# Moving the later stages' weights and activations to one place within 1024 bytes

## The chip, the core and the metric

The kernel runs on one NeuronCore of a Trainium2 chip. The metric is the device time of one execution in microseconds (us). Five engines with their own instruction streams work side by side and wait for one another by semaphores: TensorE (PE; its weight loads are listed apart as PEld), VectorE (DVE), ScalarE (ACT), GpSimd (POOL) and SyncE (SP), which issues most DMAs. The on-chip memory, SBUF, has 128 partitions; a tensor there has one address that holds for all partitions, and the addresses below are bytes within a partition.

## The reference

Inputs are x (4 batches of 1024 rows by 1024 columns), a context of the same shape, two gates and the weights of one transformer layer. Two blocks follow one another, each behind a layer norm and a gate:

```
x = x + tanh(g_xattn) * cross(layernorm(x), ctx)        # cross: both sides rounded to fp8 blocks, then x_q @ ctx_q.T per batch
x = x + tanh(g_ffn) * ffn(layernorm(x))

ffn(h): scores = h @ w_router; the 128 best rows of each batch are selected (512 rows in all)
        h1 = rms_norm(rows) ; q, k, v = h1 @ wq + bq, h1 @ wk + bk, h1 @ wv + bv   # 16 heads, 8 key heads of 128
        rotary on q and k; causal attention over the 512 rows; x1 = rows + attention @ wo
        mlp = (silu(h2 @ w_gate) * (h2 @ w_up)) @ w_down      # h2 = rms_norm(x1), 4096 wide
        the gated result is scattered back over the selected rows
```

## The kernel before

Four stages run one after another, and every matrix product in them is float32 work on TensorE in the fp32r type: each operand is split into a rounded part ("hi", "top") and the remainder ("lo", "rest"), and three matmuls stand for one product: hi by hi, hi by lo, lo by hi. Such a matmul loads 128 columns of a stationary operand (an LDWEIGHTS on PEld, 512 bytes per partition) and then streams 512 columns of a moving operand past it (2048 bytes per partition) into a PSUM bank.

1. **Cross attention** (`gated_cross_attention`, matmuls at L917). 32 tiles of 128 rows. The activations `a_hi`, `a_lo` are stationary and the context in `w_hi`, `w_lo` is moving; 48 matmuls a tile, broken by transposes of the next tile (L820, L830).
2. **Choosing rows** (`choose_rows`). The rows of highest score are found, gathered, normalised and transposed into `h_hi`, `h_lo`. Between the transposes PE runs 25 matmuls whose result nobody reads (`fill`, through `keep_clocked`, L95), stationary `c.after`, moving `c.ones`, both bf16.
3. **Attention** (`attention`). For each of 8 key heads four runs of 24 projection matmuls (L1464): a block of weights in `w_top`, `w_rest` stationary, `h_hi`, `h_lo` moving. Between them lie scores (L1478 to L1481), transposes of the probabilities (L1488) and their product with v (L1499). PE waits at L1488 for DVE, which normalises the probabilities.
4. **Output projection and MLP** (`output_and_mlp`, all at L1804). Runs of 24 matmuls into `ps_a`, `ps_b` or `ps_d`, weights stationary, moving `o_hi`, `o_lo` or `h_hi`, `h_lo`. By the loops there are 16 such runs for the projection, 64 for gate and up, and 32 for down.

The weights of stages 3 and 4 come through `WeightStream`: SP loads a 1 MB block into one of two `w_staged` slots, ACT rounds it into `w_top` (L967), POOL subtracts into `w_rest` (L971). A slot holds for each of 8 k-blocks 256 columns, so that a stationary operand begins at a multiple of 512 bytes behind the start of its tensor. A moving operand of stages 3 and 4 begins at a multiple of 2048 bytes behind the start of its tensor.

SBUF tensors are laid out one behind the other in the order of the code. The tensors made in `late_buffers` lie over `w_hi0` and `w_lo0` of stage 1, whose last use is over when the first of them is written. The constants of stage 2 are then given up again, and the keys and values of stage 3 and the rows of stage 4 lie in their place (the "hole"). Worked out from the sizes, the tensors that PE reads begin at these distances behind a multiple of 1024 bytes:

| tensors | stage and part | before |
|---|---|---|
| `a_hi`, `a_lo` | 1, stationary (and +512 for every second k-block) | 672 |
| `w_hi`, `w_lo` | 1, moving | 672 |
| `w_top`, `w_rest` | 3 and 4, stationary (704, and 192 for the second half) | 704 |
| `h_hi`, `h_lo`, `o_hi`, `o_lo` | 3 and 4, moving | 512 |
| `q_hi`, `q_lo`, `v_lo` | 3, stationary | 512 |
| `k_hi`, `k_lo` | 3, moving | 256 |
| `v_hi` | 3, stationary | 256 |
| `pt_hi`, `pt_lo` | 3, moving | 512 |

`to_line` puts in 32 bytes where an address is not a multiple of 64.

Of the kernel before, what the change touches and what calls it, by code (L numbers as in the profile page):

```python
# [11 lines left out]
BF16 = mybir.dt.bfloat16  # L12
# [5 lines left out]
P = 128  # L18
K_SEL = 128
# [72 lines left out]
def keep_clocked(pe, out, left, right, n):  # L92

    for _ in range(n):
        pe.matmul(out, left, right, start=True, stop=True)  # L95
# [10 lines left out]
def next_address(nc):  # L106
    return -(-(SBUF_TOP - nc.sbuf_bytes_remaining) // STEP) * STEP


def bytes_left(nc):  # L110
    return SBUF_TOP - next_address(nc)


def to_line(nc, sb, name):


    if next_address(nc) % LINE:
        sb(name, [P, STEP // 4])


def late_buffers(nc, ctx, g):


    B, T, D = g.x.shape
    NT, LAST = T // P, B - 1
    c = g.choose = Shared()

    def sem(name):
        return ctx.enter_context(nc.semaphore("choose_" + name))

    with ExitStack() as st:
        def sb(name, shape, dt=F32):
            return st.enter_context(nc.sbuf_tensor(name, shape, dt))

        to_line(nc, sb, "to_line0")
        top = bytes_left(nc)
        g.weights = WeightStream(nc, st, ctx, D // P, 2 * P)
        g.causal = sb("causal", [P, P], BF16)
        g.idx = sb("idx", [P, B], U32)
        g.row_gate = sb("row_gate", [P, B])  # L140
        g.row_facts = sb("row_facts", [P, B, 3])
        g.columns = sb("columns", [P, N_COLUMNS])
        g.pos_row = sb("pos_row", [P, B * K_SEL])
        g.freq_col = sb("freq_col", [P, 1])
        to_line(nc, sb, "to_line1")
        kept = bytes_left(nc)
        c.ones = sb("ones_c", [P, T // 2], BF16)
        c.after = sb("after", [P, P], BF16)
        c.place = sb("place", [P, K_SEL])
        c.batch_first = sb("batch_first", [P, B])  # L150
        c.facts = sb("facts", [P, FACTS, B * NT], BF16)
        c.rest = [sb(f"rest{i}", [P, N_FACTS, B * NT]) for i in range(2)]
        c.one_hot = [sb(f"one_hot{i}", [P, NT, K_SEL], BF16) for i in range(2)]
        c.rank = sb("rank", [P, B, NT])
        g.ranks = sb("ranks", [P, B, NT, 5])
        c.chosen = sb("chosen", [P, B, NT], BF16)
        c.place_at = sb("place_at", [P, B, NT])
        c.pos = sb("pos", [P, B])
        c.found = sb("found", [P, B, N_FACTS])
        c.half_neg = sb("half_neg_c", [P, 1])  # L160
        c.column_rows = sb("column_rows", [P, P])
        c.ln1 = sb("ln1", [P, D])
        to_line(nc, sb, "to_line2")
        end = bytes_left(nc)
    g.kept_bytes, g.hole_bytes = top - kept, kept - end

    c.S = {n: sem(n) for n in """consts consts_in facts_set pieces_ready ranked chosen placed place_at hot located pos_found idx_found row_found
        known_var known_inv compared compared_pool counted tied pos_spread tanh_half gate centred normed turned hi_kept lo_kept turned_columns""".split()}
    c.gathered = [sem(f"gathered{b}") for b in range(B)]
# [816 lines left out]
def choose_rows(nc, g):  # L986

    B, T, D = g.x.shape
# [3 lines left out]
    c = g.choose  # L992
# [4 lines left out]
    with ExitStack() as st:  # L997
# [3 lines left out]
        def ps(name, shape, dt=F32):  # L1001
            return st.enter_context(nc.psum_tensor(name, shape, dt))
# [14 lines left out]
        ps_place = ps("ps_place", [P, 512])  # L1017
# [13 lines left out]
        with nc.Block() as block:  # L1031
            @block.sync
            def _(sp):
                sp.wait_ge(U.S["base_ready"], TILES)
                sp.dma_start(g.out_rows[(TILES - 1) * P:TILES * P, :], U.x1[:, :]).then_inc(U.base_stored[(TILES - 1) % 2], 16)
                for i in range(2):
                    sp.wait_ge(U.base_stored[i], 16 * TILES // 2)
                sp.wait_ge(S["known_inv"], 1)
                for done in g.retired:
                    sp.sem_clear(done)  # L1040
# [114 lines left out]
            @block.tensor  # L1155
            def _(pe):
                def spread_places(first, end):
                    for b in range(first, end):
                        pe.wait_ge(S["pos_found"], b + 1)
                        pe.transpose(ps_pos[:, b * K_SEL:(b + 1) * K_SEL], c.pos[:, b:b + 1].broadcast_to([P, K_SEL]), g.ident[:, :]).then_inc(S["pos_spread"], 1)  # L1160

                def turn(part):
                    b, first, end = PARTS[part]
                    pe.wait_ge(S["normed"], part + 1)
                    if b >= 2:
                        pe.wait_ge(S["lo_kept"], b - 1)
                    for k in range(first, end):
                        last = pe.transpose(ps_h[b % 2][:, k * P:(k + 1) * P], normed[b % 2][:, k * P:(k + 1) * P], g.ident[:, :])
                    last.then_inc(S["turned"], 1)

                def fill(n):
                    keep_clocked(pe, ps_place[:, :], c.after[:, :], c.ones[:, :], n)

                spread_places(0, LAST)
                pe.transpose(ps_col[:, :N_COLUMNS], c.column_rows[:N_COLUMNS, :], g.ident[:N_COLUMNS, :N_COLUMNS]).then_inc(S["turned_columns"], 1)
                place_rows(pe, g, LAST, ps_place)
                locate_rows(pe, g, LAST, ps_facts, 10)
                for part in range(2):
                    turn(part)
                spread_places(LAST, B)  # L1180
                pe.wait_ge(S["place_at"], B)
                for part in range(2, len(PARTS)):
                    fill(FILL[part - 2])
                    turn(part)
                fill(FILL[-1])


# [694 lines left out]
def gated_mixture_block(nc, x, ctx_2048, g_xattn, g_ffn, w_router, wq, bq, wk, bk, wv, bv, wo, w_gate, w_up, w_down, ln1_w, ln2_w, freq, hidden, out):  # L1882
    with ExitStack() as ctx:
        def sb(name, shape, dt=F32):
            return ctx.enter_context(nc.sbuf_tensor(name, shape, dt))

        B, T, D = x.shape
        g = Shared()
        g.x, g.ctx, g.g_xattn, g.g_ffn, g.w_router, g.hidden, g.out = x, ctx_2048, g_xattn, g_ffn, w_router, hidden, out
        g.wq, g.bq, g.wk, g.bk, g.wv, g.bv, g.wo = wq, bq, wk, bk, wv, bv, wo  # L1890
        g.w_gate, g.w_up, g.w_down, g.ln1_w, g.ln2_w, g.freq = w_gate, w_up, w_down, ln1_w, ln2_w, freq
        g.out_rows = out.rearrange("b t d -> (b t) d")
        g.ident, g.ident_b = sb("ident", [P, P]), sb("ident_b", [P, P], BF16)
        g.gates = sb("gates", [P, 2])
        g.token_facts = sb("token_facts", [P, N_FACTS, B * T // P])
        g.NT = T // P
        g.before = sb("before", [P, P], BF16)
        g.LAST = B - 1
        g.retired = []
        g.shared_row = sb("shared_row", [P, D])  # L1900
        late_buffers(nc, ctx, g)
        gated_cross_attention(nc, ctx, g)

        to_line(nc, sb, "to_line3")
        sb("kept", [P, g.kept_bytes // 4])
        with ExitStack() as hole:
            g.in_hole = [[hole.enter_context(nc.sbuf_tensor(f"{n}{i}", [P, B * K_SEL], F32R)) for i in range(2)] for n in ("k_hi", "k_lo", "v_hi")]
        with ExitStack() as hole:
            g.rows_in_hole = [hole.enter_context(nc.sbuf_tensor(f"row_{j}", [P, D], F32)) for j in range(3)]
            g.ones_in_hole = hole.enter_context(nc.sbuf_tensor("ones_t", [P, P], F32))  # L1910
        sb("hole", [P, g.hole_bytes // 4])
        to_line(nc, sb, "to_line4")
        g.h_hi, g.h_lo = [sb(n, [P, D // P, B * K_SEL], F32R) for n in ("h_hi", "h_lo")]
        g.sin, g.cos = [g.shared_row[:, i * B * K_SEL:(i + 1) * B * K_SEL] for i in range(2)]
        choose_rows(nc, g)
        to_line(nc, sb, "to_line5")
        g.o_hi, g.o_lo = [sb(n, [P, wq.shape[1] // P, B * K_SEL], F32R) for n in ("o_hi", "o_lo")]
        attention(nc, g)
        output_and_mlp(nc, g)
# [30 lines left out]
```

## Time and profile before

| | us |
|---|---|
| median of 3 runs | 1486.55 |
| lowest, highest | 1486.27, 1488.45 |
| the profiled execution: its own time | 1487.87 |
| its span, from the first to the last instruction | 1486.2 |
| PE busy | 1352.7 (91%) |
| DVE, ACT, POOL busy | 957.6, 719.8, 659.0 |

The profiled execution lies 1.32 us above the median, and 1.67 us of its time lie around its span. A matmul's duration in the trace is longer than the distance to the next one's start, since the next begins while it drains; so rates are read from starts: the difference of two start times over the number of matmuls between them, called the spacing below. Starts are printed to 0.01 us, so that a spacing over 30 matmuls is good to about 0.3 ns.

### The profile page before, as it was taken

What the parts mean: (1) busy time and instruction counts of PE and PEld (TensorE: products, weight loads), DVE (VectorE), ACT (ScalarE), POOL (GpSimd) and SP (SyncE); (2) the same over time, 40 slices, a digit from 0 to 9 for tenths busy, and PEclk for the clock granted to TensorE, in tenths of its full rate; (3) what the DMA queues carried; (4) which work ended last, traced back from release to release, by engine and by line L of the source; (5) the groups of instructions that cost most, each with busy time, mean ns of one, the idle gap of its engine ahead of it and who ended that gap; (6) DMA issues with size and microseconds to landing.
All of it is one profiled execution on the core that took longest, in us unless ns stands there. A gap on an engine that the chain in (4) does not pass through costs nothing. (4 is left out here: it accounts for less than half of the span.)

```text
span 1486.2 us, 19514 instructions
## 1 busy us (share of the span) xinstructions
PE 1352.7 (91%) x6487; PEld 1102.9 (74%) x6487; DVE 957.6 (64%) x1419; ACT 719.8 (48%) x1382; POOL 659.0 (44%) x458
## 2 busy tenths in 40 slices
PE   1299999999998289999999899999999999999997
PEld 0188777778876267777777678888888888888886
DVE  7889999999886777777777442466553265155412
ACT  5889999999775644444433242332231222222210
POOL 3457777677652532222222243334344344343442
PEclk9999999999999699999999999999999999999999
DMA  5657666765452322121111343243333433333331
GB/s 200 210 187 246 245 241 244 254 227 185 156 169 87 114 72 73 54 63 55 55 55 43 114 138 89 57 113 85 100 98 85 112 85 95 102 85 107 90 85 57
DMA packets 179711, 183.28 MB, mean 123 GB/s; under 512 B 6040, under 2 KB 153536, under 8 KB 179648
## 3 DMA queue, kind: packets, MB, share of 16 engines
q1 hardware_dynamic: 177344, 174.11, 37.8%
q0 software_dynamic: 2304, 8.39, 1.6%
q8 instruction: 32, 0.52, 0.2%
q14 instruction: 31, 0.25, 0.1%
HBM read 146.82 MB, written 35.65 MB: 123 GB/s over the span
## 5 line engine op out<-in xcount | busy, mean ns | idle before, releaser
L971 POOL TENSOR_TENSOR w_rest<-w_staged,w_top 128x2048 fp32r<-128x2048 f32 x70 | 323.7, 4624 | 573.4 <-ACT w_top L967 573.4
L967 ACT ACTIVATE w_top<-w_staged 128x2048 fp32r<-128x2048 f32 x70 | 134.0, 1914 | 235.9 <-PE ps_d L1804 125.5
L917 PE MATMUL ps_o<-w_hi,a_hi 128*128 128x512 f32 x512 | 204.9, 400 | 2.8 <-issue 2.7
L917 PE MATMUL ps_o<-w_hi,a_lo 128*128 128x512 f32 x512 | 205.7, 402 | 0.0
L917 PE MATMUL ps_o<-w_lo,a_hi 128*128 128x512 f32 x512 | 201.5, 394 | 0.0
L1777 DVE TENSOR_TENSOR o_lo<-act_t,o_hi 128x512 f32 x32 | 143.7, 4491 | 36.2 <-ACT o_hi L1721 36.2
L917 PEld LDWEIGHTS ps_o<-w_hi,a_hi 128*128 128x128 f32 x512 | 97.6, 191 | 24.1 <-issue 6.1
L917 PEld LDWEIGHTS ps_o<-w_hi,a_lo 128*128 128x128 f32 x512 | 97.2, 190 | 20.3
L917 PEld LDWEIGHTS ps_o<-w_lo,a_hi 128*128 128x128 f32 x512 | 97.5, 190 | 19.6
L1464 PE MATMUL ps_proj<-h_hi,w_top 128*128 128x512 f32 x256 | 106.4, 416 | 3.8 <-DVE w_rot L1386 3.5
L1784 DVE TENSOR_TENSOR x_t<-x_t,ps_d 128x512 f32 x32 | 22.0, 687 | 134.9 <-PE ps_d L1804 134.9
L1464 PE MATMUL ps_proj<-h_lo,w_top 128*128 128x512 f32 x256 | 102.6, 401 | 0.0
L1464 PE MATMUL ps_proj<-h_hi,w_rest 128*128 128x512 f32 x256 | 102.5, 400 | 0.0
L1804 PE MATMUL ps_a<-h_hi,w_top 128*128 128x512 f32 x256 | 101.1, 395 | 1.1 <-DVE h_lo L1753 1.1
L1804 PE MATMUL ps_b<-h_hi,w_top 128*128 128x512 f32 x256 | 100.9, 394 | 0.0
L1804 PE MATMUL ps_d<-o_hi,w_top 128*128 (+1 forms) x256 | 100.9, 394 | 0.0
L1804 PE MATMUL ps_b<-h_hi,w_rest 128*128 128x512 f32 x256 | 100.4, 392 | 0.0
L1804 PE MATMUL ps_a<-h_hi,w_rest 128*128 128x512 f32 x256 | 100.4, 392 | 0.0
L1804 PE MATMUL ps_d<-o_hi,w_rest 128*128 (+1 forms) x256 | 100.4, 392 | 0.0
L1804 PE MATMUL ps_b<-h_lo,w_top 128*128 128x512 f32 x256 | 99.4, 388 | 0.0
L1804 PE MATMUL ps_a<-h_lo,w_top 128*128 128x512 f32 x256 | 99.3, 388 | 0.0
L1804 PE MATMUL ps_d<-o_lo,w_top 128*128 (+1 forms) x256 | 99.3, 388 | 0.0
(315 smaller groups left out, 3106.8 us busy)
## 6 DMA issues: line engine op xcount, KB each, us to landing
x_ring<-in_x_dram SPq DMA_DIRECT2D x32, 512.0 KB, 5.8
x_ahead<-in_x_dram SPq DMA_DIRECT2D x32, 512.0 KB, 3.3
hidden_dram<-x SPq DMA_DIRECT2D x32, 512.0 KB, 4.8
out_dram<-x SPq DMA_DIRECT2D x32, 512.0 KB, 3.6
w_staged<-in_L_ffn_w_gate_dram SPq DMA_DIRECT2D x32, 512.0 KB, 4.3
w_staged<-in_L_ffn_w_up_dram SPq DMA_DIRECT2D x32, 512.0 KB, 5.5
w_staged<-in_L_ffn_w_down_dram SPq DMA_DIRECT2D x32, 512.0 KB, 4.5
c_ahead<-in_ctx_dram SPq DMA_DIRECT2D x26, 512.0 KB, 5.7
```

The costliest lines, as they stand in the source:

```text
L917: last = pe.matmul(ps_o[i][:, cols], left[i][:, k, :], right[w][:, k, cols], start=n % (3 * KB) == 0, stop=n % (3 * KB) == 3 * KB - 1)
L967: act.activation(self.hi[slot][:, :, :], self.staged[slot][:, :, :], ACT.Copy).then_inc(self.hi_ready, 1)
L971: pool.tensor_tensor(self.lo[slot][:, :, :], self.staged[slot][:, :, :], self.hi[slot][:, :, :].bitcast(F32), ALU.subtract).then_inc(self. ...
L1464: last = pe.matmul(out[:, :], left[:, k, cols], right[:, k, :], start=t == 0, stop=t == 3 * KB - 1)
L1777: dve.tensor_tensor(g.o_lo[:, at, :], act_t[:, :].unsqueeze(1), g.o_hi[:, at, :].bitcast(F32), ALU.subtract).then_inc(S["act_lo"], 1)
L1784: dve.tensor_tensor(here, here, ps_d[h][:, :].unsqueeze(1), ALU.add).then_inc(added[h], 1)
L1804: last = pe.matmul(out[:, :].unsqueeze(1), left[:, k, cols], part[:, bass.ds(at + k, 1), :], start=start and t == 0, stop=stop and t == 3 ...
```

## The change

The small constants that live long now come first, then padding up to 448 bytes behind a multiple of 1024, and then the weight stream. The hole follows at once, so that it begins at 448 as well. In front of `h_hi` the same padding is put in, and all later tensors that PE reads follow from it, since their sizes are multiples of 1024 (`inv_rms` and what is behind it, which PE does not read, lie 64 off). So every row of the table from `w_top` on reads 448 afterwards (`w_top` and `w_rest`: 448, and 960 for the second half); the two of stage 1 stay at 672. All of these places are multiples of 64 bytes before and after. To make room, `c.ones` shrinks from 512 to 128 columns (POOL's memset of it with it), and the 25 fill matmuls take 512 columns of `c.one_hot[0]` as moving operand in its place. On no engine does an instruction come, go or change its place; no semaphore or wait changes.

```diff
+PAGE, IN_PAGE = 1024, 448
+def to_page(nc, sb, name):
+    short = (IN_PAGE - next_address(nc)) % PAGE
+    if short:
+        sb(name, [P, short // 4])
 def late_buffers(nc, ctx, g):
         to_line(nc, sb, "to_line0")
         top = bytes_left(nc)
-        g.weights = WeightStream(nc, st, ctx, D // P, 2 * P)
         g.causal = sb("causal", [P, P], BF16)
...
         g.freq_col = sb("freq_col", [P, 1])
-        to_line(nc, sb, "to_line1")
+        to_page(nc, sb, "to_page0")
+        g.weights = WeightStream(nc, st, ctx, D // P, 2 * P)
         kept = bytes_left(nc)
-        c.ones = sb("ones_c", [P, T // 2], BF16)
+        c.ones = sb("ones_c", [P, P], BF16)
...
                 def fill(n):
-                    keep_clocked(pe, ps_place[:, :], c.after[:, :], c.ones[:, :], n)
+                    keep_clocked(pe, ps_place[:, :].rearrange("p (t k) -> p t k", k=K_SEL), c.after[:, :], c.one_hot[0][:, :4, :], n)
...
         sb("hole", [P, g.hole_bytes // 4])
-        to_line(nc, sb, "to_line4")
+        to_page(nc, sb, "to_page1")
         g.h_hi, g.h_lo = [sb(n, [P, D // P, B * K_SEL], F32R) for n in ("h_hi", "h_lo")]
```

## Rows read from the trace of the kernel before

**Rows 1.** The page: PE's granted clock in 40 slices of the span, in tenths

```profile
PEclk9999999999999699999999999999999999999999
```

**Rows 2.** Busy time by stretch: attention, output projection, MLP (columns in the first line)

```profile
core 0: us, PE busy (x) PEld busy (x) DVE busy (x) ACT busy (x) POOL busy (x), PEclk, DMA share, GB/s
560.00:830.00 270.00, 250.42 (x1276) 207.80 (x1275) 193.35 (x421) 110.42 (x241) 66.23 (x15) 0.96 0.19 54
850.00:958.00 108.00, 106.22 (x511) 87.58 (x510) 33.90 (x29) 33.62 (x38) 40.71 (x11) 1.00 0.40 115
958.00:1474.00 516.00, 515.58 (x2253) 422.70 (x2251) 228.71 (x160) 130.11 (x114) 213.09 (x46) 1.00 0.33 90
```

**Rows 3.** The chain that ended last: start us, us, matmuls that follow one another

```profile
853.39 5.49 PE ps_a L1804 x24
...
1122.00 43.95 PE ps_d L1804 x192
```

**Rows 4.** The page, costliest groups: rounding of the weights, and what their engines waited for

```profile
L971 POOL TENSOR_TENSOR w_rest<-w_staged,w_top 128x2048 fp32r<-128x2048 f32 x70 | 323.7, 4624 | 573.4 <-ACT w_top L967 573.4
L967 ACT ACTIVATE w_top<-w_staged 128x2048 fp32r<-128x2048 f32 x70 | 134.0, 1914 | 235.9 <-PE ps_d L1804 125.5
```

**Rows 5.** PE in order of time, stage 1, one unbroken run: start us, us, what

```profile
471.06 0.60 PE L820 MATMUL ps_t<-ident,xq 128*128 128x128 f32 x4
471.41 0.47 PE L917 MATMUL ps_o<-w_hi,a_hi 128*128 128x512 f32 x1
...
473.11 0.39 PE L917 MATMUL ps_o<-w_lo,a_hi 128*128 128x512 f32 x1
...
479.91 0.39 PE L917 MATMUL ps_o<-w_lo,a_hi 128*128 128x512 f32 x1
```

**Rows 6.** The same view: fills at the end of attention, and bf16 fills while choosing rows

```profile
829.47 3.91 PE L95 MATMUL ps_proj<-h_hi 128*128 128x512 f32 x16
...
831.41 0.62 PE L95 MATMUL ps_proj<-h_hi 128*128 128x512 f32 x2
...
833.00 0.39 PE L95 MATMUL ps_proj<-h_hi 128*128 128x512 f32 x1
...
524.83 0.49 PE L1168 MATMUL ps_h<-ident,normed 128*128 128x128 f32 x3
525.16 2.11 PE L95 MATMUL ps_place<-ones_c,after 128*128 128x512 bf16 x9
```

**Rows 7.** Busy time and granted clock (PEclk) around these runs

```profile
471.00:480.00 9.00, 9.00 (x45) 7.53 (x43) 7.21 (x17) 5.99 (x11) 4.08 (x5) 1.00 0.57 177
830.00:833.00 3.00, 3.00 (x15) 2.44 (x13) 2.93 (x7) 1.39 (x6) 2.79 (x1) 1.00 0.00 0
1122.00:1165.00 43.00, 43.00 (x190) 35.28 (x189) 10.68 (x10) 8.19 (x5) 18.52 (x4) 1.00 0.33 88
```

**Rows 8.** PE in order of time, one step of attention

```profile
719.16 0.48 PE L1464 MATMUL ps_proj<-h_hi,w_top 128*128 128x512 f32 x1
...
720.87 0.39 PE L1464 MATMUL ps_proj<-h_lo,w_top 128*128 128x512 f32 x1
...
727.33 2.32 PE L1488 MATMUL ps_s<-ident,probs_n 128*128 128x128 f32 x10 [2.41 <-DVE probs_n L1412]
729.30 0.77 PE L1464 MATMUL ps_proj<-h_hi,w_top 128*128 128x512 f32 x1
...
730.73 0.46 PE L1464 MATMUL ps_proj<-h_hi,w_top 128*128 128x512 f32 x1
731.03 0.40 PE L1464 MATMUL ps_proj<-h_lo,w_top 128*128 128x512 f32 x1
...
735.46 0.39 PE L1464 MATMUL ps_proj<-h_hi,w_rest 128*128 128x512 f32 x1
```

**Rows 9.** PE in order of time: another step's transposes, without a lower clock

```profile
616.73 1.31 PE L1488 MATMUL ps_s<-ident,probs_n 128*128 128x128 f32 x10 [2.29 <-DVE probs_n L1412]
617.80 0.48 PE L1464 MATMUL ps_proj<-h_hi,w_top 128*128 128x512 f32 x1
```

## The prediction

> **What bounds the kernel now.** I read three things: where PE is busy, at what pace its matmuls follow one another there, and what the others wait for.
>
> The table of stretches [rows 2] has PE busy for 515.58 of 516 us in the MLP, for 106.22 of 108 us in the output projection and for 250.42 of 270 us in attention; the granted clock is 1.00 in the first two, and full in nearly all slices of the second half of the span [rows 1]. In the MLP ACT rounds weights only when PE gives a slot back, and POOL waits for ACT [rows 4]: the weights are early, and PE sets the pace. So a microsecond that PE saves there is one off the time.
>
> The pace is read in the chain [rows 3]: 24 matmuls take 5.49 us and 192 take 43.95 us, a spacing of 228.9 ns, in all runs at L1804 that are not just starting. The question is whether that is the least that such a matmul takes. It isn't. In stage 1 the matmul has the same shape, type and clock, and in an unbroken run the 30 spacings from 473.11 to 479.91 us make 6.80 us: 226.7 ns [rows 5, 7]. One could blame the stage, so the decisive rows are those of the fills at the end of attention [rows 6, 7]: `h_hi` against itself, in stage 3, at full clock. There the ninth to the sixteenth matmul span 1.59 us over 7 spacings, 227 ns. What the two fast cases share, and the slow one lacks, is in the table of addresses. In stage 1 both operands begin 672 behind a multiple of 1024 (the stationary one 512 more for every second k-block); in the fill both begin at 512. In the products of stages 3 and 4 the stationary operand is at 704 or 192 and the moving one at 512: 192 apart, up to multiples of 512. The distance from a 64-byte line doesn't sort them: 672 is off by 32 and fast, 512 is on it and fast.
>
> So I read the trace thus: the load of the next weights and the stream of the moving operand disturb each other, and by how much hangs on how their addresses stand to each other modulo 512 (or a divisor of it above 64), not on where either lies.
>
> A rule of the Trainium skill speaks against that. In TensorE: Matmul & The Clock Gate, section Step-by-step: what each phase is for, it says that PE has two independent SBUF read ports, one for the moving operand and one for the weight load, and that loading the next weights takes no read bandwidth from the running matmul. By that rule the change would save nothing on L1804, against the 5.9 us below; the rows that differ by 2.2 ns at one shape and clock are against it, and it stands as the first rival.
>
> **The change part by part.** *Products of stage 4.* Afterwards the stationary operand begins at 448 or 960 and the moving one at 448: 0 or 512 apart, which are the two distances that stage 1 has for its even and odd k-blocks, both inside the run of [rows 5]. I take the spacing of that run, 226.7 ns, so 2.24 ns less for each of 112 x 24 = 2688 matmuls: 6.0 us. A run that starts after a pause pays an opening first: its first seven spacings take 1.70 us in stage 1 [rows 5] and 1.71 us with the offsets of now [rows 8], so openings stay what they are, and don't take part in the saving. Stage 4 has about six of them, 6 x 7 x 2.24 ns = 0.1 us. That leaves 5.9 us, all on the path.
>
> *Projections in attention.* Of a run of 24, some 16 matmuls lie behind the opening: 16 x 2.24 = 36 ns. Each step has four runs. One of them lies ahead of the transposes for which PE waits 2.41 us on DVE [rows 8]: what it saves only makes that wait longer. The other three stand between that wait and the scores that start DVE's next normalising, so they count: 8 steps x 3 x 36 ns = 0.86 us, of which I take 0.8, since some stretches run at the lower clock. One more thing is to be seen in [rows 8]: after that wait the 19 spacings from 731.03 to 735.46 us are 233.2 ns, at the same addresses. So the pace at the offsets of now is not one number but at least two that hold themselves up, depending on how the run began. In stage 1 no run of this length stays at anything but 226.7, so I expect the third value to go; that is worth 19 x 6.5 ns = 0.1 us a time and is not in the sum.
>
> *Scores and the product with v.* 24 short matmuls a head, 384 in all, go from 256 apart (or 0, with `v_lo`) to 0. No run of them is long enough to settle, so the trace does not show the effect. Bound: a gain or a loss of 2.24 ns each, 0.9 us either way. I take 0.
>
> *Transposes.* They start every 107 to 110 ns from `xq` at 672 [rows 5] (0.60 us for four, less the last one's 0.28) and from `normed` at 640 alike [rows 6] (0.49 us for three, less 0.27); the moving operand `ident` stays where it is. Cost 0.
>
> *Fills while choosing rows.* 25 bf16 matmuls at 216 ns [rows 6] (2.11 us for nine, less the 0.38 of the last) take another moving operand of the same width. Even at 227 ns they cost 25 x 11 ns = 0.3 us, and they stand where PE would wait for normalised rows anyway. Cost 0; nor is there a gain in the narrower memset of `c.ones`, on POOL while stage 1 runs on PE.
>
> *The others.* DVE, ACT, POOL and the DMAs get operands that lie at multiples of 64 as before. I take 0.
>
> *The granted clock in attention.* In 270 us it is 0.96 on the mean [rows 2], so about 20 us are spent at 1.2 GHz instead of 2.4: it falls where PE has stood still ahead of the transposes. One such episode: the ten transposes take 1.97 us until the next matmul starts [rows 8] instead of 1.07 us [rows 9], and the next three spacings 1.43 us instead of the 0.73 that three of an opening's seven take on the mean: 1.6 us. Not every such wait brings one: that at 616.73 us doesn't. Shorter steps may add or drop one or two; which, the rows don't tell. I take 0 and put 1.6 us either way (3.2 for two) into the range.
>
> **Sum.** 5.9 + 0.8 = 6.7 us. From the profiled execution that is 1487.87 - 6.7 = 1481.2 us; it stands 1.32 us above the median of the runs, from which 1486.55 - 6.7 = 1479.9 us follows. Bounds: 1.6 to 3.2 us of clock and 0.9 of short matmuls give 1477 to 1483.5 for this case alone.
>
> **Rivals.**
> *Nothing changes.* The place of the operands to each other is not what sets 228.9; it is, say, the alternation of two weight tensors or of two loops. For it: the value of 233.2 at unchanged addresses, which says that more than addresses decides. Against it: stage 1 alternates its operands in the same pattern and is fast. It gives 1486.5. (The Trainium skill's rule on the two read ports, cited above, comes to the same time.)
>
> *Slower.* The pace depends on how a run begins, and the new offsets make the wrong one of the values that hold themselves up the usual one. 233.2 ns in place of 228.9 over 2688 matmuls costs 11.6 us, and over the 16 settled matmuls of 24 counted runs of attention 1.7: 1499.8. It decides as soon as the mean spacing at L1804 passes 228.9. For it: that value is there in [rows 8], 448 itself occurs nowhere in the trace of before, and stage 4's long runs keep whatever they fall into. Against it: at distances of 0 and 512 all long runs seen settle at 226.7 to 227.
>
> *Much faster.* With the right place the disturbance goes altogether and a matmul takes 216 ns as the bf16 fills do. 2688 x 12.9 ns is 34.7 us, with 384 settled ones of attention (24 x 16) 5 more: 1446.9. Against it: distances of 0 and 512 are just what stage 1 has, and it shows 226.7; the bf16 load is also half the bytes.
>
> **How the numbers follow.** My forecast has 0.78, nothing 0.11, slower 0.07, much faster 0.04. What a measurement here can tell from no change is about 0.2%, 3.0 us: faster means under 1483.6, slower over 1489.5. Of the forecast 0.03 lies above 1483.6, where lower-clock episodes eat half of the gain. So faster 0.75 + 0.04 = 0.79, same 0.11 + 0.03 = 0.14, slower 0.07. The range goes from 1476.5 to 1486.9: it holds the forecast with its bounds and no change, and leaves out the two far cases.
>
> **What would show it.** In the changed kernel's trace the chain should have 192 matmuls of `ps_d` in 43.5 us and 384 in 87.0, with runs of 24 in 5.44, while stage 1 stays at 226.7. The MLP from its first steady matmul to the transposes at the end shrinks by 5 us. The wait ahead of the transposes in attention stays at 2.4 us or grows by hundredths. I am wrong if L1804 stays at 228.9 (nothing), or shows two paces in different runs, or if the saving at L1804 is there and the time doesn't follow, which would put the loss into attention's clock.

## The result, and the profile after

| | before | after |
|---|---|---|
| median, us (9 runs each) | 1486.49 | 1480.28 |
| lowest, highest, us | 1485.53, 1488.45 | 1478.50, 1485.24 |
| the profiled execution, us | 1487.87 | 1478.67 |
| its span, us | 1486.2 | 1477.0 |

The change makes the kernel faster: the ratio of the times is 0.996, with a 95% interval of 0.9949 to 0.9972. That is 6.2 us between the medians.

The chain that ended last, in the changed kernel (start us, us, matmuls that follow one another):

```profile
849.55 5.44 PE ps_a L1815 x24
...
1115.95 43.52 PE ps_d L1815 x192
...
1377.07 87.05 PE ps_d L1815 x384
```

L1815 is what was L1804. Where [rows 3] have 43.95 us for 192 matmuls there are 43.52: 226.7 ns each instead of 228.9, the spacing of stage 1. The stretches that answer to [rows 2] (attention, output projection, MLP; the last ends at 1464 us here):

```profile
560.00:830.00 270.00, 249.48 (x1280) 206.70 (x1278) 196.23 (x430) 111.56 (x246) 68.96 (x15) 0.97 0.19 53
850.00:958.00 108.00, 106.12 (x514) 88.08 (x513) 35.82 (x33) 37.70 (x41) 41.19 (x12) 1.00 0.36 101
958.00:1464.00 506.00, 506.00 (x2233) 418.74 (x2231) 225.37 (x156) 125.96 (x110) 211.09 (x46) 1.00 0.34 91
```

PE is still busy without a break in the MLP: nothing else became the bound there.

The two profiled executions differ by 9.2 us, more than the medians. From the starts of the first and last matmuls of each stage the difference splits into 5.7 us in stage 4 (631.0 to 625.3), 2.9 us in attention (311.6 to 308.7), 0.5 us up to the last matmul of stage 1, whose code and addresses are the same, 0.3 us in choosing rows, and -0.3 us at the end. How much of the 2.9 us belongs to the change is a question for the experiments.

### The profile page after: what moved, and what is told of

Read it like the earlier page. It is cut to its first block and busy times, and to the rows that moved or that the text cites. A ratio compares the mean times of both kernels' runs of the same rounds, so it can differ in the third digit from the quotient of the medians.

```text
span 1477.0 us, 19514 instructions
## 1 busy us (share of the span) xinstructions
PE 1342.6 (91%) x6487; PEld 1099.2 (74%) x6487; DVE 956.4 (65%) x1419; ACT 718.9 (49%) x1382; POOL 656.7 (44%) x458
## 5 line engine op out<-in xcount | busy, mean ns | idle before, releaser
L1815 PE MATMUL ps_a<-h_hi,w_top 128*128 128x512 f32 x256 | 99.8, 390 | 1.2 <-DVE h_lo L1764 1.2
L1815 PE MATMUL ps_b<-h_hi,w_top 128*128 128x512 f32 x256 | 99.7, 389 | 0.0
L1815 PE MATMUL ps_b<-h_hi,w_rest 128*128 128x512 f32 x256 | 99.6, 389 | 0.0
L1815 PE MATMUL ps_a<-h_hi,w_rest 128*128 128x512 f32 x256 | 99.6, 389 | 0.0
L1815 PE MATMUL ps_a<-h_lo,w_top 128*128 128x512 f32 x256 | 99.6, 389 | 0.0
L1815 PE MATMUL ps_b<-h_lo,w_top 128*128 128x512 f32 x256 | 99.6, 389 | 0.0
L1815 PE MATMUL ps_d<-o_lo,w_top 128*128 (+1 forms) x256 | 99.6, 389 | 0.0
L1815 PE MATMUL ps_d<-o_hi,w_top 128*128 (+1 forms) x256 | 99.6, 389 | 0.0
L1815 PE MATMUL ps_d<-o_hi,w_rest 128*128 (+1 forms) x256 | 99.6, 389 | 0.0
```

The lines of the kernel that those rows point to most:

```text
L1815: last = pe.matmul(out[:, :].unsqueeze(1), left[:, k, cols], part[:, bass.ds(at + k, 1), :], start=start and t == 0, stop=stop and t == 3 ...
```

## The experiments

**Theory A**: the spacing of the fp32r matmuls hangs on the distance between the operands' addresses (stationary minus moving), modulo some power of two; where they lie does not matter. **Rival B**: the place (448 within 1024) matters. **Rival C**: the constants that moved, or the other fill operand, brought part of it. **Rival D**: the alternation of three pairs of tensors in a product sets 228.9, not addresses.

### 1. Only the distance, elsewhere

```diff
         to_line(nc, sb, "to_line4")
+        sb("pad", [P, 192 // 4])
```

This is the kernel before with one line more.

> The kernel before with one line more: 192 bytes of padding ahead of h_hi, so that all moving operands of stages 3 and 4 begin at 704, where the weights are. Nothing else moves; keys and v_hi stay at 256, c.ones and the fills as before. Theory A (the distance between the two operands modulo 512 decides, not where they lie): the chain shows 43.5 us for 192 matmuls of ps_d (226.7 ns each) and the time falls by as much as the whole change brought, 5.5 to 7 us against before. Rival B (448 itself, the place within 1024 bytes, decides): 43.95 us stay, time within 1.5 us of before. Rival C (small constants in front, or the other fill operand, brought part of it): between the two.

Measured: 1480.17 us median, ratio 0.9964 (0.9952 to 0.9976). Its chain:

```profile
1114.88 43.52 PE ps_d L1804 x192
...
1375.99 87.05 PE ps_d L1804 x384
```

So the whole gain is there with one line, the moving operands at 704 instead of 448. B and C fall: neither the value 448 nor the moved constants nor the fills have a share that can be seen.

### 2. The distance by itself

```diff
+                def pace(n, left, right):
+                    pe.transpose(ps_ss[:, :P], g.ident[:, :], g.ident[:, :])
+                    keep_clocked(pe, ps_d[0][:, :], left, right, n)
+                for d in (*range(0, 512, 32), 16, 48, 512, 704, 1024):
+                    pace(48, flat[:, 2048 + d // 4:2176 + d // 4], flat[:, :512])
+                for s in (16, 32, 64, 192, 448):
+                    pace(48, flat[:, 2048 + s // 4:2176 + s // 4], flat[:, s // 4:512 + s // 4])
```

(`flat` is `o_hi` as one row, 512 behind a multiple of 1024; the same groups follow in bf16. This work comes on top of the kernel's.)

> The kernel before, and behind its last instruction groups of 48 fp32r matmuls with a stationary operand d bytes (modulo 512 and more) away from the moving one, both out of o_hi, each group behind one transpose; their result is not read. Order of the groups: 96 to warm up at d = 0; d = 0, 32, 64 ... 480, then 16, 48, 512, 704, 1024; then d = 0 with both operands 16, 32, 64, 192, 448 bytes further on; then the bf16 form at d = 0, 32, 64, 128, 192, 256. Theory A: d = 0, 512, 1024 settle at 226.7 ns, d = 192 and 704 at 228.9 (or 233.2), other distances each at a value of their own between 216 and 234; the groups that move both operands settle at 226.7 whatever the shift; bf16 stays at 216 throughout. Rival B (the place decides): the shifted groups differ among themselves by 2 ns or more. Rival D (the alternation of tensors in the products decides, not addresses): all distances settle at 226.7.

Measured, over the last 24 spacings of each group:

| distance in bytes | 0 | 32 | 64 | 96 | 128 | 160 | 192 | 224 |
|---|---|---|---|---|---|---|---|---|
| spacing, ns | 226.7 | 233.3 | 233.3 | 234.2 | 232.1 | 233.3 | 228.9 | 233.3 |
| and 256 more, ns | 226.7 | 233.3 | 233.3 | 234.2 | 232.1 | 233.3 | 228.9 | 233.3 |

Distances of 512 and 1024 give 226.7, 704 gives 228.9, 16 and 48 give 233.3. With both operands moved on together by 32, 64, 192 or 448 bytes the spacing stays at 226.7; by 16 it is 231.1. In bf16 it is 215.8 at all six distances. Groups of 48 in order of time in this trace (start us, us with the opening): distances 0, 32, 128, 192, 256, both moved by 16, both by 448, and bf16 at 64, of which one record is missing:

```profile
1499.35 11.16 PE L95 MATMUL ps_d<-o_hi 128*128 128x512 f32 x48
...
1510.37 11.44 PE L95 MATMUL ps_d<-o_hi 128*128 128x512 f32 x48
...
1544.35 11.39 PE L95 MATMUL ps_d<-o_hi 128*128 128x512 f32 x48
...
1566.93 11.25 PE L95 MATMUL ps_d<-o_hi 128*128 128x512 f32 x48
...
1589.35 11.18 PE L95 MATMUL ps_d<-o_hi 128*128 128x512 f32 x48
...
1735.16 11.34 PE L95 MATMUL ps_d<-o_hi 128*128 128x512 f32 x48
...
1779.44 11.19 PE L95 MATMUL ps_d<-o_hi 128*128 128x512 f32 x48
...
1811.52 10.52 PE L95 MATMUL ps_d<-o_hi 128*128 128x512 bf16 x47
```

One matmul repeated over and over reproduces both paces of the kernel at their distances, 228.9 at 192 and 226.7 at 0. D falls. The period is 256 bytes, and the kernel before stood at the second-best of the eight distances.

### 3. 256 apart in the kernel

```diff
-def to_page(nc, sb, name):
-    short = (IN_PAGE - next_address(nc)) % PAGE
+def to_page(nc, sb, name, more=0):
+    short = (IN_PAGE + more - next_address(nc)) % PAGE
...
-        to_page(nc, sb, "to_page0")
+        to_page(nc, sb, "to_page0", 256)
```

> The changed kernel with the weights alone 256 bytes further on: weights at 704 modulo 1024, moving operands at 448, 256 apart modulo 512; keys and v_hi go to 704 too. Theory A with modulus 512: L1815 is not at 226.7; it settles at 228.9 or more and the gain of the change is gone or turned into a loss: 1485 to 1498 us. Theory A with modulus 256 or 128: 226.7 ns and 1480.3 us as with the change. Rival B (places near 448 decide, of the moving operand): 1480.3 as well, told apart by the first experiment.

Measured: 1479.53 us, ratio 0.9959 (0.9945 to 0.9972).

```profile
1115.66 43.52 PE ps_d L1815 x192
...
1376.78 87.05 PE ps_d L1815 x384
```

Modulus 256 (or a divisor) holds in the products too. With experiment 2, where 128, 64 and 32 apart are slow, it is 256.

### 4. The other fill operand alone

```diff
-                    keep_clocked(pe, ps_place[:, :], c.after[:, :], c.ones[:, :], n)
+                    keep_clocked(pe, ps_place[:, :].rearrange("p (t k) -> p t k", k=K_SEL), c.after[:, :], c.one_hot[0][:, :4, :], n)
```

> The kernel before with the other moving operand of the 25 bf16 fills alone (one_hot0 instead of ones_c). Theory A: the fills keep 216 ns and the time stays within 1 us of before. Rival C: the fills change their pace or the clock behind them, and the time moves by 1 to 3 us.

Measured: 1486.03 us against 1485.88, ratio 0.9999 (0.9989 to 1.0008); the fills keep their 216 ns. Nothing of the gain comes from here.

### 5. 32 bytes apart in the kernel

```diff
-        to_page(nc, sb, "to_page0")
+        to_page(nc, sb, "to_page0", 32)
```

(with the `more` of experiment 3)

> The changed kernel with the weights alone 32 bytes further on (480 modulo 1024), 32 from the moving operands. By the scan this distance settles at 233.3 ns. Theory A (distance modulo 256): L1815 goes to 233.3, 192 matmuls of ps_d take 44.8 us; stage 4 grows by 2688 x 6.6 ns = 17.7 us over the changed kernel and attention by 24 x 16 x 6.6 ns = 2.5 us, so 1498 to 1501 us, slower than before. Rival E (in the products, where three pairs of tensors alternate, the scan's values don't hold, and a distance other than 192 costs no more than 192 did): 1485 to 1488 us.

Measured: 1499.58 us, ratio 1.009 (1.0074 to 1.0107), slower than before by 13.8 us.

```profile
1128.72 44.80 PE ps_d L1815 x192
...
1397.52 89.61 PE ps_d L1815 x384
```

44.80 us over 192 is 233.3 ns, the scan's value. Rival E of that expectation falls, and the table of experiment 2 can be used to reckon with: between the best and this distance lie 19.3 us of this kernel's time (1480.28 to 1499.58), 17.0 of them in stage 4 of the profiles (625.3 to 642.3).

### 6. How wide the operands are

```diff
+                for cols in (128, 96, 64, 32):
+                    for d in (0, 32, 128, 192):
+                        pe.transpose(ps_ss[:, :P], g.ident[:, :], g.ident[:, :])
+                        keep_clocked(pe, ps_d[0][:cols, :], flat[:, 2048 + d // 4:2048 + d // 4 + cols], flat[:, :512], 48)
+                for wide in (384, 256, 128):
...
```

> The kernel before, and behind its last instruction groups of 48 fp32r matmuls, each group behind one transpose, result not read: after a warm-up of 96, stationary widths of 128, 96, 64 and 32 columns at distances 0, 32, 128, 192 each, moving width 512; then moving widths 384, 256, 128 with 128 stationary columns at the same distances. Theory A (the weight load takes read slots from the moving stream): what lies above the 213.3 ns that 512 columns take at 2.4 GHz shrinks with the stationary width, at distance 0 from 13.4 ns to about 10, 7 and 3.5 ns above, and the extra of distance 32 (6.6 ns) shrinks alike; with narrower moving operands the extra stays the same in ns until the load itself sets the pace. Rival F (a fixed cost of an fp32r matmul, load or not): 226.7 ns at every stationary width.

Measured, mean of the last 24 spacings of a group in ns, at distances 0, 32, 128, 192:

| stationary x moving columns | 0 | 32 | 128 | 192 |
|---|---|---|---|---|
| 128 x 512 | 226.7 | 233.3 | 232.1 | 228.9 |
| 96 x 512 | 230.0 | 228.9 | 231.7 | 233.3 |
| 64 x 512 | 230.0 | 231.7 | 231.1 | 228.3 |
| 32 x 512 | 231.7 | 240.0 | 231.0 | 231.1 |
| 128 x 384 | 173.3 | 173.3 | 175.8 | 173.3 |
| 128 x 256 | 120.0 | 118.3 | 118.5 | 117.8 |
| 128 x 128 | 111.7 | 111.7 | 111.7 | 111.7 |

Rows of that trace, in order: 128, 64 and 32 stationary columns at distance 0, 32 columns at distance 32, and 256 moving columns at 0 and 192:

```profile
1497.97 11.16 PE L95 MATMUL ps_d<-o_hi 128*128 128x512 f32 x48
...
1587.46 11.30 PE L95 MATMUL ps_d<-o_hi 128*64 128x512 f32 x48
...
1632.12 11.37 PE L95 MATMUL ps_d<-o_hi 128*32 128x512 f32 x48
1643.35 11.71 PE L95 MATMUL ps_d<-o_hi 128*32 128x512 f32 x48
...
1711.21 5.99 PE L95 MATMUL ps_d<-o_hi 128*128 128x256 f32 x48
...
1728.66 5.90 PE L95 MATMUL ps_d<-o_hi 128*128 128x256 f32 x48
```

The first row repeats four distances of experiment 2 on another chip, and gives the same four values. Of the expectations neither side is borne out. A narrower weight load is not cheaper: at distance 0 it makes the matmul slower, by 3 to 5 ns, and with 32 columns a distance of 32 costs 8 ns more than 0, where it cost 6.6 at full width. So the picture that the load takes read slots from the stream in proportion to its bytes does not fit; and a fixed cost would not move with the width either. What holds at distance 0 with 128 stationary columns is a line: from 256 to 512 moving columns the spacing grows by 106.7 ns, 0.417 ns a column, and 13.3 ns come on top at 256, 384 and 512. Which distance is best depends on both widths; 0 is best for 128 x 512, the shape of this kernel's products, and not for 128 x 256. What in the engine makes it so stays open.

### 7. The clock in attention

In the profiles the time of attention (from its first projection matmul to the first one of stage 4) goes with the number of stretches at 1.2 GHz within it. All but one in each profile begin between 0.2 us before and 1.4 us after the start of transposes for which PE has waited; the other one, which the changed kernel's profile lacks, lies in the first projections, about 1 us behind a wait of 3.5 us for DVE:

| profile | attention, us | stretches at 1.2 GHz | stage 4, us |
|---|---|---|---|
| before | 311.6 | 7 | 631.0 |
| after | 308.7 | 5 | 625.3 |
| experiment 1 | 310.9 | 7 | 625.4 |
| experiment 3 | 310.9 | 7 | 625.4 |
| experiment 4 (addresses of before) | 311.4 | 7 | 632.6 |
| experiment 5 | 314.4 | 8 | 642.3 |
| experiment 7 | 301.4 | 1 | 625.4 |

(Experiment 4 has one more stretch in stage 4, hence 632.6.) At an equal number, 7, the better distance saves 0.5 to 0.7 us of attention (311.4 and 311.6 to 310.9); the other 2.2 us between the first two profiles go with two stretches fewer. To test that, the last kernel fills the wait in the changed kernel with nine matmuls whose result nobody reads (the added `wait_ge` holds PE until `ps_v`, into which they write, has been worked in):

```diff
                         if not proj:
                             fill(16)
+                        else:
+                            pe.wait_ge(S["v_lo_kept"], n)
+                            keep_clocked(pe, ps_v[:, :], g.h_hi[:, 0, :P], g.h_hi[:, 0, :], 9)
                         turn(head)
```

> The changed kernel with nine more fill matmuls of 2.2 us in all, ahead of the transposes for which PE stands still for 2.4 us in attention (out into ps_v, not read). If the spread of the runs and the part of the profiled difference that L1815 does not explain come from the episodes of lower clock that follow those waits (5 to 7 in a profile, 1.1 to 1.6 us each): few or no episodes between 560 and 830 us in the trace, attention shorter by 5 to 9 us, time 1471 to 1475 us, narrower spread. If the episodes cost nothing that counts: 1480 us, or a little more where the fills run over.

Measured: 1471.03 us, ratio to before 0.9903 (0.9886 to 0.9919), four runs between 1469.91 and 1471.46. Its stretch of attention, its wait at the transposes, and one row of its chain:

```profile
560.00:830.00 270.00, 261.81 (x1376) 217.03 (x1375) 198.72 (x437) 112.81 (x251) 70.08 (x19) 1.00 0.18 51
...
PE ps_s L1499 <- DVE probs_n L1423: 4.0, 8, 1.1
...
1107.18 43.52 PE ps_d L1818 x192
```

The granted clock is 1.00 where it was 0.97, attention is 7.3 us shorter than in the profile of the change, stage 4 is as it was, and the median falls by 9.2 us more. Of the 8.8 us between the two profiled executions, 1.5 lie ahead of the end of stage 1, where nothing was changed, so part of the 9.2 may be scatter.

The steps show where the 7.3 us come from. A waiting step of the changed kernel without a stretch, from its transposes to the next ones, takes as long as such a step of this kernel (first two rows: changed kernel; last two: this one):

```profile
762.87 1.31 PE L1499 MATMUL ps_s<-ident,probs_n 128*128 128x128 f32 x10 [2.51 <-DVE probs_n L1423]
...
779.64 1.25 PE L1499 MATMUL ps_s<-ident,probs_n 128*128 128x128 f32 x10
...
684.18 1.31 PE L1499 MATMUL ps_s<-ident,probs_n 128*128 128x128 f32 x10 [0.50 <-DVE probs_n L1423]
...
700.96 1.25 PE L1499 MATMUL ps_s<-ident,probs_n 128*128 128x128 f32 x10
```

That is 16.77 and 16.78 us. With a stretch the changed kernel's steps take 18.34 to 18.39, so one costs 1.6 us; the one in the first projections costs 0.7 (30.1 us to the first transposes instead of 29.4). Five stretches fewer at 1.6 and one more at 0.7 make 7.3 us: what the fills save is the stretches. The spread of these four runs is 1.6 us, that of the changed kernel's nine 6.7. This version beats both kernels.

## Why the prediction was right, and where it was off

**The pace of the products.** The step from 228.9 to 226.7 ns at L1804, read from stage 1 and from the fills, came out to the digit: the chain shows 43.52 and 87.05 us where 43.5 and 87.0 were expected, and experiments 1, 2 and 5 show that it is the distance that does it. The reading left the modulus at 512 or a divisor above 64; experiments 2 and 3 make it 256. That the load of the next weights and the stream disturb each other was the picture behind it, and it is not shown: experiment 6 fits no form of it that was written down.

**Stage 4.** 5.7 us instead of 5.9. From one L1804 matmul to the next the spacings sum to 5.8 us less. The step that failed is "all on the path": two waits, within the output projection and at its end, take 0.1 us of it back. The chain of the changed kernel there (start us, us, what):

```profile
867.79 5.04 DMA base<-out_dram,idx
872.86 2.42 DVE row L1752
...
878.47 4.81 DVE scaled L1762
...
886.57 0.62 ACT square L1717
887.24 1.95 PE ps_ss L1823 x16
```

PE arrives earlier at the sum of squares and waits for a gathered row that DVE has to work in first; from the last matmul ahead of it to its first one there are 0.46 us instead of 0.38. Ahead of the MLP PE runs seven fill matmuls and waits for `h_lo`; from the last of these to the first product there are 1.56 us instead of 1.53. In the MLP nothing was lost: 529.5 us became 524.5, the 5 us that were forecast.

**Attention.** 0.8 us was expected, and 0.5 to 0.7 is what the profiles with equal numbers of low-clock stretches show. The step that failed is that three of the four runs of a step count: only two do. Half of a step lies between the transposes that don't wait and those that do, and holds two runs; it takes 18.97 us before ([rows 8] have its end, 727.33), 18.98 after and 18.96 with experiment 5's slow pace. PE, POOL and DVE in order of time, first four rows before, last four after:

```profile
708.36 1.25 PE L1488 MATMUL ps_s<-ident,probs_n 128*128 128x128 f32 x10
...
712.60 0.68 DVE L1391 TENSOR_TENSOR turned_qk<-u,w_rot 128x512 f32<-128x512 f32 x1
...
715.83 4.60 POOL L971 TENSOR_TENSOR w_rest<-w_staged,w_top 128x2048 fp32r<-128x2048 f32 x1 [13.42 <-ACT w_top L967]
...
717.69 3.29 DVE L1391 TENSOR_TENSOR turned_qk<-u,w_rot 128x512 f32<-128x512 f32 x1
...
706.58 1.25 PE L1499 MATMUL ps_s<-ident,probs_n 128*128 128x128 f32 x10
...
714.06 4.61 POOL L982 TENSOR_TENSOR w_rest<-w_staged,w_top 128x2048 fp32r<-128x2048 f32 x1 [14.17 <-ACT w_top L978]
...
715.87 3.34 DVE L1402 TENSOR_TENSOR turned_qk<-u,w_rot 128x512 f32<-128x512 f32 x1
...
725.56 1.31 PE L1499 MATMUL ps_s<-ident,probs_n 128*128 128x128 f32 x10 [2.50 <-DVE probs_n L1423]
```

The first run's saving lets DVE start its second rotation earlier, but that rotation takes 3.34 us instead of 3.29 (0.68 elsewhere) and ends, in both kernels, 0.5 us behind POOL's `w_rest` and 12.6 us behind the transposes; why it ends there no experiment tests. So the saving of both runs goes into PE's wait: over the eight steps it grows from 17.7 to 18.3 us. The other half, from the waiting transposes to the next, is where the gain is. Without a stretch at the lower clock it took 16.85 us before, from 616.73 [rows 9] to

```profile
633.58 1.25 PE L1488 MATMUL ps_s<-ident,probs_n 128*128 128x128 f32 x10
```

and takes 16.77 after (762.87 to 779.64, shown above): 0.08 us in each of eight steps, 0.6 us. The rows that answer to [rows 8], where the lower clock set in after the transposes this time:

```profile
688.21 1.34 PE L1499 MATMUL ps_s<-ident,probs_n 128*128 128x128 f32 x10 [2.52 <-DVE probs_n L1423]
689.28 0.71 PE L1475 MATMUL ps_proj<-h_hi,w_top 128*128 128x512 f32 x1
689.78 0.63 PE L1475 MATMUL ps_proj<-h_lo,w_top 128*128 128x512 f32 x1
```

The third value, 233.2 ns in an attention run, occurs in no settled run of the changed kernel's attention, as expected. It occurs in one run each of the profiles of before and of experiment 4, both behind a stretch at the lower clock. The scan at 192 shows 228.9 alone, so what sets the third value there stays open. The scores and the product with v, taken at 0, stayed at it: 2.35 us for sixteen and 1.85 for twelve matmuls of a step before, 2.35 and 1.84 after. They went from 256 apart to 0, which with a period of 256 is no change.

**The clock** was priced at nothing with 1.6 us either way for one stretch. The price holds behind the transposes (18.34 to 18.39 us with one, 16.77 without), and the two stretches by which the first two profiles differ are within what was allowed. Over the nine runs the number is not known, but the granted clock of each is on record: 0.975 and 0.974 in the two slowest (1482.59 and 1485.24 us), 0.977 to 0.981 in the others. It is not all of the spread: in the profiles of the kernels the last matmul of stage 1 starts anywhere from 482.9 to 486.6 us, with the same work for PE ahead of it.

**The rivals.** "Nothing changes" fell with experiments 1 and 2. The Trainium skill's rule that was set against the change (TensorE: Matmul & The Clock Gate, section Step-by-step: what each phase is for: loading the next weights takes no read bandwidth from the running matmul) would have left the time as it was. The bf16 form, 215.8 ns at every distance, agrees with that, and fp32r, 226.7 to 234.2, does not; whether read bandwidth is what is lost there no run shows. "Slower" had its price right, 233.3 ns, but not its reason: it comes with distances such as 32 (experiment 5), not with the way a run begins, and 0 is not one of them. "Much faster" was left out rightly: no distance tried gives an fp32r matmul of this shape less than 226.7.

**The sum.** 6.7 us forecast, 6.2 between the medians, in a spread of several us. By the profiles the addresses gave 5.7 us in stage 4 and 0.6 in attention, 6.3 together. The bounds behind the range don't add up as written: 3.2 and 0.9 us either way of 1479.9 reach from 1475.8 to 1484.0, not from 1477 to 1483.5; the result is inside both.

## What to carry to other kernels

Read the spacing of matmuls from their starts, one stage against another: two stages with the same shape, type and clock and different spacings are a finding, and what differs between them, here the distance of two addresses, is the lead. For fp32r products of 128 stationary by 512 moving columns, put weights and activations a multiple of 256 bytes apart, counting the steps of the loops: one line of padding did what the whole change did, and 19 us lay between the best distance and one 32 bytes off. Then look at how often the clock falls behind a wait of PE: nine fill matmuls in a wait of 2.5 us were worth 9.2 us between the medians, more than the addresses with 6.2. And a saving that stands ahead of a wait for another engine, here two of four runs in a step, makes the wait longer and the time no shorter.

## What the runs showed that was not expected

- The spacing has a period of 256 bytes in the distance, and its steps are not even: 0 is best, 192 is next, and 64, which is as far from a multiple of 256 on the other side, is among the worst (233.3).
- Both operands moved on by 16 bytes cost 4.4 ns at distance 0 (231.1), while moving them by 32, 64, 192 or 448 costs nothing.
- At distance 0 a narrower stationary operand made the matmul slower, 231.7 ns with 32 columns, and 240.0 at distance 32.
- bf16 with the same widths shows none of it: 215.8 ns at all six distances.
